# A transformer block on eight cores: the first half of the rotation tables loaded ahead of the second half's tokens

### What is the reference?

```python
x = x + ln(attention(ln(x)))      # 16 heads of 8; rotary q, k; random-feature exp
x = x + ln(channel_mix(ln(x)))    # gated, squared relu, previous token mixed in
x = x + ln(recurrence(ln(x)))     # h = lam * h + bu along the sequence
x = x + ln(moe(ln(x)))            # 8 experts, top 2, and a shared SwiGLU
```

```python
q, k, v = split(ln(x) @ w_qkv.T)
rot(t):  re = t1 * cos - t2 * sin
         im = t1 * sin + t2 * cos
phi  = exp(sorf(rot(t)) - |t|^2 / 2)     # sorf: three signed Hadamard transforms
out  = phi_q @ (phi_k^T v) / (phi_q @ sum(phi_k))
```

### What does the change do?

The transfer of the first half of the rotation tables is issued fifth instead of seventh: ahead of token pairs 2 and 3 rather than behind them. The transfers, their sizes and their semaphores stay, and so does every list of the other engines.

```diff
             load_x(1)
             sp.dma_start(cst[:, :], consts).then_inc(l_cst, 16)
             sp.dma_start(wqkv_sb[:, :, :], wqkv).then_inc(l_qkv, 16)
+            load_rope(0)
             load_x(2)
             load_x(3)
-            load_rope(0)
             load_rope(1)
             sp.dma_start(mats_sb[:, :, :], mats).then_inc(l_mats, 16)
             sp.dma_start(wg_st[:, :], wg).then_inc(l_gate, 16)
```

### What did one profiled run look like?

How to read it: one execution, slowest core, us unless ns; L and a number is a source line. 1 busy time by engine, 2 the same in 40 slices (tenths; PEclk the granted TensorE clock), 3 DMA queues, 4 the chain that set the end, 5 groups by cost and what they waited for, 6 DMA issues and landing times.

```text
span 137.8 us, 3151 instructions; the slowest of 8 cores (136.3 to 137.8 us)
## 1 busy us (share of the span) xinstructions
PE 128.4 (93%) x1154; PEld 104.8 (76%) x1154; DVE 88.5 (64%) x313; ACT 65.2 (47%) x191; POOL 84.2 (61%) x123
## 2 busy tenths in 40 slices
PE   6889997989889999999999999999999999999970
PEld 2237797654347667889999978998898899999960
DVE  1477833939979999977978982597455224746221
ACT  4025394753566375487577554233551712264310
POOL 1484033168742576659679679840989986159851
PEclk9999999999999999999999999999999999999999
DMA  8599980000000000000000000000001000002001
GB/s 67 181 271 387 286 273 21 0 5 0 2 5 2 2 0 0 5 0 2 0 0 5 0 0 0 0 5 2 0 2 38 5 0 0 0 0 74 7 0 38
DMA packets 2575, 5.81 MB, mean 42 GB/s; under 512 B 256, under 2 KB 1408, under 8 KB 2560
## 3 DMA queue, kind: packets, MB, share of 16 engines
q1 hardware_dynamic: 2560, 5.62, 14.3%
HBM read 5.09 MB, written 0.52 MB: 41 GB/s over the span
## 4 chain that ended last, share of the span: by engine, by line
PE 87%; DMA 3%; ACT 2%; DVE 2%; issue 2%; POOL 1%; POOLq 1%; SPq 0%; DVEq 0%; ACTq 0%
PE bank L1038 18%; PE bank L979 10%; PE bank L980 10%; PE bank L982 10%; PE bank L581 5%; PE bank L638 4%; DMA xres<-x 3%; PE bank L276 3%; PE bank L655 3%; PE bank L529 3%; PE bank L398 2%; PE bank L675 2%; PE bank L537 2%; PE bank L601 2%; PE bank L876 1%
## 5 line engine op out<-in xcount | busy, mean ns | idle before, releaser
L1009 POOL TENSOR_TENSOR kphi<-kphi,wu_st 128x256 f32<-128x256 f32 (+1 forms) x33 | 29.4, 918 | 10.2 <-ACT wu_st L943 9.3
L1000 DVE TENSOR_TENSOR kphi<-bank,wg_st 128x256 f32<-128x256 f32 (+3 forms) x42 | 21.3, 510 | 21.3 <-PE bank L982 12.0
L992 ACT ACTIVATE wg_st<-bank 128x256 f32<-128x256 f32 (+3 forms) x42 | 18.8, 452 | 27.9 <-PE bank L982 27.7
L1038 PE MATMUL bank<-wd_sb,kphi 128*128 128x128 f32 (+1 forms) x224 | 30.0, 274 | 0.0
L1038 PEld LDWEIGHTS bank<-wd_sb,kphi 128*128 128x128 f32 (+1 forms) x224 | 28.3, 191 | 0.8
L979 PE MATMUL bank<-xh,wg_lo 128*128 128x256 f32 (+3 forms) x42 | 15.3, 364 | 0.0
L979 PE MATMUL bank<-xh,wu_lo 128*128 128x256 f32 (+3 forms) x42 | 15.2, 361 | 0.0
L980 PE MATMUL bank<-xh,wu_hi 128*128 128x256 f32 (+3 forms) x42 | 13.4, 319 | 0.0
L982 PE MATMUL bank<-xl,wg_hi 128*128 128x256 f32 (+3 forms) x42 | 13.4, 319 | 0.0
L980 PE MATMUL bank<-xh,wg_hi 128*128 128x256 f32 (+3 forms) x42 | 13.4, 319 | 0.0
L982 PE MATMUL bank<-xl,wu_hi 128*128 128x256 f32 (+3 forms) x42 | 13.4, 318 | 0.0
(11 more groups left out here) (178 smaller groups left out, 278.5 us busy)
## 6 DMA issues: line engine op xcount, KB each, us to landing
cos_sin<-rope SPq DMA_DIRECT2D x2, 512.0 KB, 8.1
wd_sb<-wd SPq DMA_DIRECT2D x1, 896.0 KB, 16.2
wg_st<-wg SPq DMA_DIRECT2D x1, 884.0 KB, 10.2
wu_st<-wu SPq DMA_DIRECT2D x1, 880.0 KB, 13.1
xres<-x SPq DMA_DIRECT2D x4, 128.0 KB, 4.9
out<-xres SPq DMA_DIRECT2D x4, 128.0 KB, 1.7
mats_sb<-mats SPq DMA_DIRECT2D x1, 320.0 KB, 8.6
cst<-consts SPq DMA_DIRECT2D x1, 263.0 KB, 5.5
```

Source lines behind the costliest of these rows:

```text
L992: act.activation(sil[0:m, n % SIL_RING, 0:x_wide(b)], banks[hidden_bank(b, k, 0)][0:m, 0:x_wide(b)], ACT.Silu).then_inc(x_sil, 1)
L1000: dve.tensor_tensor(gc[0:m, n % GU_RING, 0:x_wide(b)], banks[hidden_bank(b, k, 1)][0:m, 0:x_wide(b)], sil[0:m, n % SIL_RING, 0:x_wide(b)], ...
L1009: pool.tensor_tensor(z, z, cw[:, x_cols(b)], ALU.mult).then_inc(x_gc, 1)
L1038: ins = pe.matmul(y, gc[0:m, n % GU_RING, q * P:(q + 1) * P], wd_sb[0:m, j, :], start=(k == 0 and (apart or q == 0)), stop=(k == NJ - 1 an ...
```

### How fast was the old version?

| | |
|---|---|
| median of the timed runs | 139.71 us |
| lowest | 139.54 us |
| profiled execution: its own time | 139.62 us |
| its span, slowest core (core 4) | 137.8 us |
| spans of the eight cores | 136.3 to 137.8 us |
| granted TensorE clock, by core | 0.994 to 1.000 |
| TensorE matmul busy | 128.4 us, 93% |
| VectorE / ScalarE / GpSimd busy | 64% / 47% / 61% |
| chain that ended last: TensorE / DMA | 87% / 3% |

### What happened to the run time?

Slower: a run takes 3.1% more time than it did.

| | before | after |
|---|---|---|
| timed beside each other, us, four runs each | 139.54, 139.71, 145.01, 156.58 | 144.20, 144.44, 144.61, 145.01 |
| median | 142.36 | 144.53 |
| profiled execution | 139.62 | 144.44 |
| span of its slowest core | 137.8 (core 4) | 142.6 (core 2) |
| granted clock of that core | 1.000 | 0.975 |

The changed kernel takes 1.031 times as long, 95% interval 1.019 to 1.044. It is slower by 3%, and 2% lies within the interval.

A forecast was written before the change was run, and what follows sets the result against it. TensorE, 93% busy, was taken to bound most of the kernel, an ordered relay between engines the first 15 us. A 2.0 us wait less 0.6 slack gave 139.7 + 1.4 = 141.1 us, range 139.9 to 142.4.

The forecast's parts named there:

- Nothing is gained from the table's earlier arrival: First half's tables: their first reader, at 12.47 us, stood behind VectorE's own normalising, not the transfer, so no gain.
- The third pair lands about 2 us later, near 10.3 us: Token pair read at 8.33 us before: it would land near 10.3 us, leaving VectorE idle about 2.0 us.
- The 1.9 us: Load queue: time that 524 KB put ahead cost at the third slice's 271 GB/s.
- 0.5 to 0.9 us of slack are used up, and TensorE slips by 1.4 us: TensorE near 10 to 13 us: 2.0 us of VectorE idling less 0.6 us slack gives a 1.4 us slip.
- The two ways named: VectorE's idling holds back sorf_b, needed by TensorE at 10.57 us, and the second half's xn, needed at 13.08 us.
- A longer idle time could lower the clock: TensorE near 10 us: a few us of matmuls would take twice as long, over 142.5 us; slower by over 2%: 0.12.
- Nearly all of the slip reaches the end: TensorE's chain after the slip has almost no gap to make it good: 139.7 + 1.4 = 141.1 us.

### Why the prediction failed in size: one landing for all cores, and a clock priced at nothing

The forecast was 141.1 us (139.9 to 142.4) and slower by 1%; measured were 144.5 us and slower by 3.1% (1.9 to 4.4%). The main cause of the outcome is that on some cores the third token pair is read 2.8 to 3.9 us later, that TensorE then stands idle for 1.9 to 3.6 us, and that its granted clock falls from 1.00 to 0.50 for 3.4 to 6.8 us. On the slowest core the later start cost 3.2 us and the low clock 2.6 us more, of which 1.1 us was won back and 4.8 us reached the end.

Two terms of the forecast's sum failed. TensorE's slip was put at 1.4 us, from one core's mean transfer rate, and was 3.2 us on the slowest core. The fall of the clock was put at nothing, and cost 2.6 us there.

- **Nothing is gained from the table's earlier arrival.** This held. Its first reader stood behind VectorE's normalising before the change, and no wait of VectorE for the table shows on any core after it.
- **The third pair lands about 2 us later, near 10.3 us.** This is the first step that failed. The median of the eight first reads is 10.4 us, but no core had it there: four read the pair by 9.7 us and four at 11.1 us or later. The 1.9 us came from one core's mean rate, and the metric is the slowest core. There the pair was read at 12.6 us, 3.9 us later; from 6 to 8 us that core moved 188 GB/s and its neighbour 367. Half the table ahead, 256 KB, gave nearly as late tokens on some cores (11.2 us) and still 2.0% more time, so bytes over a mean rate don't tell the tail.
- **0.5 to 0.9 us of slack are used up, and TensorE slips by 1.4 us.** Slack is the time by which a result lay ready before it was needed. Its size was about right: on the seven cores whose read came later, TensorE slipped by 0.4 to 1.2 us less than the read, and by 0.7 us less on the slowest. The two ways named, the sign products and the normalised tokens, both exist: with the sign products moved ahead of the wait, a hole of 3.2 us stood at the transposes instead, and the time stayed at 144.4 us. Only the size was off, with the landing: 3.2 us on the slowest core, and 0.2 to 1.3 us on the four cores whose tokens were read by 9.7 us.
- **A longer idle time could lower the clock.** It was named, with about the right consequence (over 142.5 us), and given a chance of 0.12 and no place in the sum. This is the second step that failed, and the larger: 2.6 us on the slowest core, against 1.8 us by which the slip was too small. Ten matmuls on zeros, put where TensorE had stood idle, kept the clock at 1.00 and brought 144.5 down to 141.4 us. The kernel before with the same ten took 141.7 us, so with the idle time filled the late tokens cost nothing more that can be measured, and a delay of about 2 us with the clock kept up costs about 1.4%. With the old load order, a delay put on VectorE alone lowered the clock on seven of eight cores and took 143.5 us; there one core with an idle time of 1.67 us kept its clock and ended at 137.8 us, and three with the same idle time and a fallen clock at 139.1 to 139.6.
- **Nearly all of the slip reaches the end.** This held in the main: of 5.8 us at the first matmuls on key features 4.8 us were left at the end.

The Trainium skill, "TensorE: Matmul & The Clock Gate", section "Terms", puts the penalty of a low clock at the time spent in it, times what is missing to full rate. By that, with the slowest core's clock at 0.50 from 13.7 to 18 us and at 0.67 on average from 18 to 20, the estimate is 2.8 us; the trace agrees, with 2.6 us measured over the same instructions.

What stays open: what makes a core's loads late, why half the bytes made it hardly better, and why the clock falls on one core and not on another after the same idle time.

### What carries over to other kernels?

Where the metric is the slowest of several cores, take a transfer's landing from all of them and price a reordering at the latest, not at one core's mean rate. A hole that a change tears into a dense stream of matmuls costs its length and then the half-speed work behind it, so a risk to the clock belongs in the sum, with its price, and not in the chances alone. To tell the two prices apart, fill the hole with idle matmuls in both kernels.

### What did the runs show of the hardware?

- Neighbouring cores that load at the same time can be served very unequally: 144 and 382 GB/s, 188 and 367, 198 and 330, 182 and 362 from 6 to 8 us. Before the change the four twos stood at 291 to 399 GB/s each. Both of two can be low as well: 69 and 79 GB/s with half the table ahead, 175 and 159 with the sign products moved.
- TensorE's clock did not answer to the hole's length alone. After an idle time of 1.67 us, with VectorE held up, it fell to 0.50 on cores 0, 4 and 5 and stayed at 1.00 on core 7; with half the table ahead it fell after 1.67 us on core 0 and stayed up after 1.64 us on core 4. In the changed kernel it fell after 1.91, 2.25, 2.68 and 3.55 us, and stayed up after 0.54 and 0.61 us; with only the last pair behind the table it fell on one core after two idle times of 0.55 and 0.71 us close together. The low stretches lasted 3.4 us, or 6.8 us on core 2.
- The fall need not come while TensorE is idle. In the changed kernel it came at 12.5 us on core 2, during the idle time, but on cores 0, 4 and 6 only 1.4 to 1.8 us after the matmuls had started again (core 0: started again at 12.22 us, clock 1.00 until 13.5 us and 0.50 from 13.75 us).
- The kernel before is not wholly free of it. Of fifteen executions of it timed beside the experiments, three (141.25, 141.5 and 142.87 us) had one or two cores at 138.9 to 141.1 us with a mean clock of 0.972 to 0.988, as the changed kernel has. No trace of them was kept, so that a late load did it there too is not shown.
